# Cross-attention and MoE kernel: two score banks, weight pieces ahead of the attention product, router weights in one pass, a shorter block table, the last sums on three engines, and one unread product per slot

## The diff under test

Up to group 19 the scores use two banks, S_ps and G_ps[1], and TensorE computes those of group s + 2, not s + 1, at the start of slot s. In those slots the piece of folded weights stands ahead of the attention product, and the transposes of the next tile's x come one slot earlier. The maxima of the router are read from PSUM without a copy and kept for all tiles, and the weights of the two experts are computed once for all tiles near the end. The block table counts in rows in place of blocks and has fewer steps. After the last pair, y loads no longer wait for buffers; in six of the eight tiles VectorE adds the first row, ScalarE scales the second and GpSimd adds it; stores go out by the queue of SyncE. A partition now holds two consecutive tokens of each sequence, so that loads of x and stores move 1 KB runs and loads of y 2 KB runs (512 B and 1 KB before). In slots 1 to 19 and 32 to 41 TensorE does one more product of 256 columns whose result nothing reads.

```diff
-ROUND = 12582912.0
+ROUND_P = 1610612736.0
...
+    SHARED = [t for t in range(NT) if t % 4]
...
-    x_t = x.rearrange("(t b) (s p) d -> t p (b s) d", b=BT, p=P)
-    out_t = out.rearrange("(t b) (s p) d -> t p (b s) d", b=BT, p=P)
+    x_t = x.rearrange("(t b) (p s) d -> t p b s d", b=BT, p=P)
+    out_t = out.rearrange("(t b) (p s) d -> t p b s d", b=BT, p=P)
-    results_t = results.rearrange("(t k p a) d -> t p k a d", k=KT, p=P, a=2)
+    results_t = results.rearrange("(t b p n) d -> t p b n d", b=BT, p=P, n=4)
...
-        y_in = sb("y_in", [P, 4, KT, 2, D])
+        y_a = a_sb[:, :, :, :, :].rearrange("p n b h j -> p (n b h j)").rearrange("p (n k a d) -> p n k a d", k=KT, a=2, d=D)
+        y_b = sb("y_b", [P, 4, KT, 2, D])
+        def y_in(t):
+            return (y_a, y_b)[t // 4][:, t % 4, :, :, :]
...
             T_USES += [("r", s - F0)] if 0 <= s - F0 < PAIRS else []
-            T_USES += [("x", t + 1)] if k == 2 and t + 1 < NT else []
+            T_USES += [("x", t + 1)] if k == 1 and t + 1 < NT else []
+            T_USES += [PIECE[s]] if s in PIECE and s < F0 else []
             T_USES += [("x2", t - 1)] if k == 3 and 1 <= t <= NT else []
-            T_USES += [PIECE[s]] if s in PIECE else []
+            T_USES += [PIECE[s]] if s in PIECE and s >= F0 else []
         T_AT = {use: n for n, use in enumerate(T_USES)}
+        def S_of(g):
+            return G_ps[1] if g % 2 == 1 and g < F0 else S_ps
...
                 sp.wait_ge(S[f"y_saved{n}"], len(range(n, PAIRS, 3)) * 32)
+            sp.wait_ge(S["s_ready"], G)
             for t in range(NT):
-                if t >= 4:
-                    sp.wait_ge(S["sum_done"], t - 3)
-                sp.dma_start(y_in[:, t % 4, :, :, :], results_t[t]).then_inc(S[f"y_loaded{t % 4}"], 16)
+                sp.dma_start(y_in(t).rearrange("p (b s) a d -> p b (s a) d", b=BT), results_t[t]).then_inc(y_sem[t], 16)
+            for t in range(NT):
+                sp.wait_ge(out_sem[t], 1)
+                sp.dma_start(out_t[t], x_bs[:, t, :, :, :]).then_inc(S["stored"], 16)
...
-                wait(pe, "s_sub", g)
-                mm(S_ps[:, :], xT[:, t % 2, k * P:(k + 1) * P],
+                wait(pe, "s_sub", g if g > F0 else g - 1)
+                mm(S_of(g)[:, :], xT[:, t % 2, k * P:(k + 1) * P],
                    a_sb[:, t // 2 % 2, t % 2 * BT + k // 2, :, :].rearrange("p h j -> p (h j)"),
                    start=True, stop=True).then_inc(S["s_ready"], 1)
...
+            scores(1)
...
+            def keep_busy(ps):
+                mm(ps[:, 0:256], ident[:, :], wqT[:, 0:256], start=True, stop=True)
             for s in range(SLOTS):
                 t, k = divmod(s, KT)
-                if s + 1 < G:
+                if s + 2 < F0:
+                    scores(s + 2)
+                if F0 <= s + 1 < G:
                     scores(s + 1)
...
-                if k == 2 and t + 1 < NT:
+                if k == 1 and t + 1 < NT:
                     x_T(t + 1)
+                if s in PIECE and s < F0:
+                    piece(*PIECE[s])
                 if 1 <= s <= G:
                     attn(s - 1)
                 if k == 3 and 1 <= t <= NT:
                     x2_T(t - 1)
-                if s in PIECE:
+                if s in PIECE and s >= F0:
                     piece(*PIECE[s])
                 if 0 <= s - F0 - 2 < PAIRS:
                     down(s - F0 - 2)
+                if 1 <= s < F0:
+                    keep_busy(G_ps[0])
+                if G <= s < G + 10:
+                    keep_busy(S_ps)
...
-            def top_exp(t):
-                act.wait_ge(S["top_ready"], t + 1)
-                nc.scalar.activation(top_e[:, :, :], top_d[:, :, :], ACT.Exp).then_inc(S["top_exp"], 1)
+            def top_exp():
+                act.wait_ge(S["top_ready"], 1)
+                nc.scalar.activation(top_e[:, :, :, :], top_d[:, :, :, :], ACT.Exp).then_inc(S["top_exp"], 1)
...
-                if k == 1 and 2 <= t <= NT + 1:
-                    top_exp(t - 2)
...
-                if k == 2 and t + 1 < NT:
+                if k == 1 and t + 1 < NT:
                     xT_evac(t + 1)
+                if s in PIECE and s < F0:
+                    piece_evac(*PIECE[s])
                 if k == 3 and 1 <= t <= NT:
                     x2T_evac(t - 1)
-                if s in PIECE:
+                if s in PIECE and s >= F0:
                     piece_evac(*PIECE[s])
                 if k == 2 and 1 <= t <= NT:
                     norm2(t - 1)
-
-            for t in range(NT):
-                act.wait_ge(S["sum_done"], t + 1)
-                act.dma_start(out_t[t], x_all[:, t, :, :]).then_inc(S["stored"], 16)
+                if s == SLOTS - KT:
+                    top_exp()
+            act.wait_ge(S["w_step"], 4)
+            for t in SHARED:
+                act.wait_ge(y_sem[t], 16)
+                for k in range(KT):
+                    last = nc.scalar.mul(y_in(t)[:, k, 1, :], y_in(t)[:, k, 1, :], w_all[:, t, k, 1:2])
+                last.then_inc(S["y_scaled"], 1)
...
+            for n, t in enumerate(SHARED):
+                pool.wait_ge(S["y_scaled"], n + 1)
+                pool.wait_ge(S["sum_half"], n + 1)
+                gp.tensor_tensor(x_all[:, t, :, :], x_all[:, t, :, :], y_in(t)[:, :, 1, :], ALU.add).then_inc(out_sem[t], 1)
...
             def route_top(t):
-                at = t * 3
+                at = t * 2
+                lg = R_ps[:, 0:KT * E].rearrange("p (k e) -> p k e", e=E)
                 dve.wait_ge(S["lg_ready"], t + 1)
-                V.tensor_copy(lg[:, :, :], R_ps[:, 0:KT * E].rearrange("p (k e) -> p k e", e=E)).then_inc(S["route_step"], 1)
+                for k in range(KT):
+                    last = V.max(top[:, t, k, :], lg[:, k, :])
+                last.then_inc(S["route_step"], 1)
                 dve.wait_ge(S["route_step"], at + 1)
                 for k in range(KT):
-                    last = V.max(top[:, k, :], lg[:, k, :])
+                    last = V.max_index(top_at[:, k, :], top[:, t, k, :], lg[:, k, :])
                 last.then_inc(S["route_step"], 1)
-                dve.wait_ge(S["route_step"], at + 2)
-                wait(dve, "top_exp", t)
-                V.tensor_tensor(top_d[:, :, :], top[:, :, :], top[:, :, 0:1].to_broadcast([P, KT, 8]), ALU.subtract
-                                ).then_inc(S["top_ready"], 1)
-                for k in range(KT):
-                    last = V.max_index(top_at[:, k, :], top[:, k, :], lg[:, k, :])
-                last.then_inc(S["route_step"], 1)
...
-            def route_w(t):
-                at = t * 5
-                dve.wait_ge(S["top_exp"], t + 1)
-                V.tensor_reduce(den_a[:, :], top_e[:, :, :], AX_X, ALU.add)
-                V.tensor_tensor(den_b[:, :], top_e[:, :, 0], top_e[:, :, 1], ALU.add).then_inc(S["w_step"], 1)
-                dve.wait_ge(S["w_step"], at + 2)
-                V.scalar_tensor_tensor(den[:, :], den_a[:, :], NORM_EPS, den_b[:, :], ALU.mult, ALU.add).then_inc(S["w_step"], 1)
-                dve.wait_ge(S["w_step"], at + 3)
-                V.reciprocal(den_inv[:, :], den[:, :]).then_inc(S["w_step"], 1)
-                dve.wait_ge(S["w_step"], at + 4)
-                V.tensor_tensor(w_all[:, t, :, :], top_e[:, :, 0:2], den_inv[:, :].unsqueeze(2).to_broadcast([P, KT, 2]), ALU.mult
+            def weights_d():
+                V.tensor_tensor(top_d[:, :, :, :], top[:, :, :, :], top[:, :, :, 0:1].to_broadcast([P, NT, KT, 8]), ALU.subtract
+                                ).then_inc(S["top_ready"], 1)
+
+            def weights():
+                dve.wait_ge(S["top_exp"], 1)
+                V.tensor_reduce(den_a[:, :, :], top_e[:, :, :, :], AX_X, ALU.add)
+                V.tensor_tensor(den_b[:, :, :], top_e[:, :, :, 0], top_e[:, :, :, 1], ALU.add).then_inc(S["w_step"], 1)
+                dve.wait_ge(S["w_step"], 1)
+                V.scalar_tensor_tensor(den[:, :, :], den_a[:, :, :], NORM_EPS, den_b[:, :, :], ALU.mult, ALU.add).then_inc(S["w_step"], 1)
+                dve.wait_ge(S["w_step"], 2)
+                V.reciprocal(den_inv[:, :, :], den[:, :, :]).then_inc(S["w_step"], 1)
+                dve.wait_ge(S["w_step"], 3)
+                V.tensor_tensor(w_all[:, :, :, :], top_e[:, :, :, 0:2], den_inv[:, :, :].unsqueeze(3).to_broadcast([P, NT, KT, 2]), ALU.mult
                                 ).then_inc(S["w_step"], 1)
...
+                if t in STEPS:
+                    wait(dve, "table_step", (t - 1) * 8)
                 if t == NT - 1:
-                    V.tensor_tensor(pad_at[:, :], R_ps[0:1, 64 + KT * E:64 + (KT + 1) * E], base_raw[:, 0:E], ALU.add
-                                    ).then_inc(S["pads_ready"], 1)
-                if t in STEPS:
-                    wait(dve, "table_ready", 2 * (t - 1))
-                    V.tensor_copy(cnt[:, :], R_ps[0:1, 64 + KT * E:64 + (KT + 1) * E]).then_inc(S["cnt_ready"], 1)
```

(117 more changed lines are left out.)

10 lines of the change are left out of this document (3 added, 7 removed).

## The program it belongs to

```python
x = x + xattn(layernorm(x), ctx)       # x: 16 x 256 x 128, ctx: 16 x 64 x 96, 8 heads of 64, softmax over 64 keys
x = x + moe(layernorm(x))
# xattn: softmax(q k^T / 8) v, then @ Wout + bout
# moe: softmax router over 8 experts, the best 2 of each token, weights divided by their sum (+1e-8);
#      expert e: (silu(h @ Wg[e] + bg[e]) * (h @ Wu[e] + bu[e])) @ Wo[e] + bo[e], M = 256
```

## Where the time went without the edit

| | before |
|---|---|
| median of 3 runs | 359.2 us (356.22 to 363.17) |
| the profiled execution: its own time, its span | 354.83 us, 353.0 us |
| busy: TensorE, VectorE, ScalarE, GpSimd | 274.4, 215.0, 170.5, 202.9 us |
| chain that ended last: PE, DVE, issue, DMA, ACT, POOL, SP queue | 40, 19, 10, 9, 8, 5, 5% |
| granted clock of TensorE, 0 to 240, 240 to 280, 280 to 320 us | 1.00, 0.91, 1.00 |
| GpSimd, one 128x512 float32 operation on two SBUF operands (probs, L713) | 1.051 us |

### One profiled run, no edit

How to read it: one execution, slowest core, us unless ns; L and a number is a source line. 1 busy time by engine, 2 the same in 40 slices (tenths; PEclk the granted TensorE clock), 3 DMA queues, 4 the chain that set the end, 5 groups by cost and what they waited for, 6 DMA issues and landing times.

```text
span 353.0 us, 6405 instructions
## 1 busy us (share of the span) xinstructions
PE 274.4 (78%) x1440; PEld 187.9 (53%) x1440; DVE 215.0 (61%) x828; ACT 170.5 (48%) x325; POOL 202.9 (57%) x239
## 2 busy tenths in 40 slices
PE   4987887988778779989998977989577999994000
PEld 4754564655456546655665755666354667663000
DVE  0436776878797893878587676574523233332396
ACT  2244546364533657975979655655133354542000
POOL 4102666486848756456876687777777546456000
PEclk9999999999999999999999999999899899998555
DMA  7008795825040431240252132141333332110696
GB/s 192 17 0 209 198 205 156 226 69 130 30 104 24 110 92 42 59 114 30 68 127 70 33 112 69 48 124 58 88 109 98 95 88 79 32 35 24 209 305 200
DMA packets 49257, 35.99 MB, mean 102 GB/s; under 512 B 6626, under 2 KB 46200, under 8 KB 49221
## 3 DMA queue, kind: packets, MB, share of 16 engines
q1 hardware_dynamic: 40644, 25.05, 27.8%
q0 software_dynamic: 4352, 8.43, 7.6%
q10 hardware_dynamic: 4224, 2.10, 2.0%
HBM read 18.15 MB, written 11.64 MB: 84 GB/s over the span
## 4 chain that ended last, share of the span: by engine, by line
PE 40%; DVE 19%; issue 10%; DMA 9%; ACT 8%; POOL 5%; SPq 5%; DVEq 2%; POOLq 0%; ACTq 0%
PE G_ps L487 9%; PE O_ps L403 6%; PE Y_ps L506 4%; PE S_ps L380 4%; PE T_ps L497 3%; PE T_ps L367 3%; PE T_ps L370 3%; DMA b_sb<-bs 3%; DVE x_all L987 3%; DVE x_all L982 2%; POOL expert_rows_scratch L722 2%; PE T_ps L477 2%; POOL token_rows_scratch L739 2%; DMA expert_rows_scratch<-xn_b,slot 2%; SPq L247 2%
## 5 line engine op out<-in xcount | busy, mean ns | idle before, releaser
L739 POOL DMA_INDIRECT token_rows_scratch<-y_sb,xr x72 | 71.2, 988 | 35.5 <-issue 19.6
L487 PE MATMUL G_ps<-wgu,xrT 128*128 x144 | 71.4, 620 | 0.0
L713 POOL TENSOR_TENSOR probs<-probs,r_inv 128x512 f32<-128x512 f32 x32 | 33.6, 1051 | 45.4 <-DVE r_inv L829 45.0
L938 DVE TENSOR_TENSOR h_sb<-G_ps,g_act 128x256 f32<-128x256 f32 x72 | 29.0, 422 | 41.5 <-ACT g_act L616 41.3
L403 PE MATMUL O_ps<-b_sb,pT 128*128 128x128 f32 x256 | 36.1, 284 | 12.0 <-ACT pT L576 12.0
L506 PEld LDWEIGHTS Y_ps<-wo,hT 128*128 128x128 f32 x288 | 37.2, 192 | 14.9 <-issue 14.2
L621 ACT COPY hT<-T_ps 128x512 f32<-128x512 f32 x36 | 21.0, 584 | 49.6 <-PE T_ps L497 49.6
L403 PEld LDWEIGHTS O_ps<-b_sb,pT 128*128 128x128 f32 x256 | 31.2, 191 | 21.3 <-ACT pT L576 16.4
L948 DVE TENSOR_TENSOR y_sb<-Y_ps,bo_all 128x128 f32<-128x128 f32 x72 | 17.7, 286 | 36.8 <-issue 28.7
L506 PE MATMUL Y_ps<-wo,hT 128*128 x288 | 38.1, 275 | 1.1 <-DVE y_sb L948 1.1
L722 POOL DMA_INDIRECT expert_rows_scratch<-xn_a,slot x32 | 32.8, 1024 | 6.6 <-issue 6.3
(11 more groups left out here) (140 smaller groups left out, 449.4 us busy)
## 6 DMA issues: line engine op xcount, KB each, us to landing
xr<-expert_rows_scratch SPq DMA_DIRECT2D x72, 64.5 KB, 1.9
b_sb<-bs SPq DMA_DIRECT2D x32, 128.0 KB
y_in<-token_rows_scratch SPq DMA_DIRECT2D x8, 512.0 KB, 5.1
x_all<-in_x_dram SPq DMA_DIRECT2D x8, 256.0 KB, 4.4
xn_b<-xn_a SPq DMA_DIRECT2D x8, 256.0 KB, 2.7
out_dram<-x_all ACTq DMA_DIRECT2D x8, 256.0 KB, 4.3
token_rows_scratch<-y_sb,xr POOLq DMA_INDIRECT x72
wgu<-in_L_ffn_W_gate_dram SPq DMA_DIRECT2D x8, 128.0 KB, 3.3
```

What stands on the lines that cost most here:

```text
L487: mm(G_ps[i][:, :], xrT[:, j % 2, i * P:(i + 1) * P], wgu[:, bass.ds(expert[2 * j + i], 1), :].rearrange("p a m -> p (a m)"), start=True, ...
L713: gp.tensor_tensor(probs[:, g % 4, :, :], probs[:, g % 4, :, :], r_inv[:, g % 2, :].unsqueeze(2).to_broadcast([P, H, J]), ALU.mult).then_i ...
L739: gp.indirect_dma_start(results, bass.IndirectOffsetOnAxis(ap=xr[:, j % NXR, i, D:ROW].bitcast(U32), axis=0), y_sb[:, j % 3, i, :], None, ...
L938: V.tensor_tensor(h_sb[:, j % 2, i, :], G_ps[i][:, M:2 * M], g_act[:, i, :], ALU.mult).then_inc(S["h_done"], 1)
```

## Forecast, written ahead of the run

TensorE, already near 80% busy, was to become the bound in the attention slots; gains of 7 us there, 3 us in the mixed slots and 5 us in the tail, 15 us off 359.2, gave 344 us, range 335 to 352.

## Measured

Faster: a run takes 2.8% less time than it did.

The changed kernel takes 347.45 us (median of four runs, 346.47 to 348.56); the kernel before took 358.15 us (four runs, 356.22 to 363.17) beside it. The ratio is 0.972, with a 95% interval of 0.965 to 0.979: faster. Executions over 1.5% above the fastest of their kernel are left out of all ratios, which therefore are not the quotients of the medians; the traces with one score bank and without the unread products are of such executions. The two profiled executions took 348.56 and 354.83 us, 6.3 us apart, so the traces show a little over half of the 10.7 us between the medians; the kernel before spreads more from run to run.

A forecast was written before the change was run, and what follows sets the result against it.

The forecast's parts named there:

- The attention slots: About 31 to 130 us, some 5 us a slot: 7 us of gain counted, not the 30 us of waits.
- The wait of VectorE for scores: From about 31 to 130 us VectorE lost 20.2 us to scores not yet there; scores two groups ahead should mostly end it.
- the wait for the copy: TensorE's weight loads lost 16.4 us to ScalarE's copy of the transposed probabilities; the piece placed ahead fills it with due work.
- The unread products: Extra TensorE products nothing reads: about 0.43 us a slot, some 8 us over 19 slots, part falling into pauses.
- The late ten: Extra TensorE products nothing reads, from slot 32 on: they fall into waits for the lists; nothing counted.
- The mixed slots: Up to about 245 us: VectorE's smaller load is on the path only now and then, 3 us for three tiles.
- for the weights of a tile: VectorE's computation of the router's weights, taken as 1.65 us a tile, which the change removes from each tile.
- The tail: After the last pair of blocks: VectorE keeps 10 of 16 passes of 1.15 us; 5 us net gain if DMA keeps up.

## Looking back

### Why the prediction was right, and where its sum was off

The main cause of the gain is the order of TensorE's work in the attention slots: the piece of folded weights now stands between the transposes of the probabilities and the product that needs them, so TensorE works where it waited for ScalarE's copy. With the piece alone (and ScalarE's copy of it) put back behind that product, the kernel took 353.1 us, 0.997 of the kernel before on the same chip, where the changed kernel has 0.972; the stretch from the first scores to the first expert product went from 102.9 back to 109.8 us, and TensorE's matmuls waited 12.0 us for the copy, as they did before the change; as changed it was 2.6 us.

The prediction gave 344 us and a range of 335 to 352, and 347.45 was measured. Its direction held, and so did its mechanism in the attention slots; that of the tail did not. Of its 15 us, 10.7 came by the medians and 6.9 by the two traces from the first scores on. Point by point:

- **The attention slots, 7 us forecast.** 5.7 us came. The 7 was a judgement and no sum of rows, so that it came close is in part luck. The net hides two larger numbers: with the order of before and all else as changed the stretch from the first scores to the first expert product took 11.7 us more, and without the unread products 6.2 us less. The prediction said that TensorE would become the bound, and from 40 to 80 us it did: busy 19.76 of 20 us from 60 to 80 us, against 17.45 before. From 80 to 120 us it was busy 18.66 and 17.24 of 20.
- **The wait of VectorE for scores.** The prediction counted its 20.2 us and the wait for the copy as two sources of gain. The first was hardly a source by itself: with one score bank the wait was back at 17.3 us, and the kernel took 344.6 us, 0.970 of the kernel before, no different from two banks; the stretch was 1.7 us longer, 104.6 us. From 40 to 80 us TensorE was busy 19.7 of 20 us either way. With the piece behind the product the second bank is worth more: 1.028 of the kernel before without it and 0.997 with it, 114.6 and 109.8 us in that stretch, of which the granted clock, lower twice in the longer one, can be up to 3.4 us by its rows.
- **The unread products.** Forecast: 0.43 us each, some 8 us, part of it in pauses. Without them the stretch was 6.2 us shorter, 0.33 us for each of 19, of which the granted clock, which fell to 0.50 once in the changed kernel's stretch and not in this one, can be up to 1.7 us in all. The pauses did not take them up, and not only because the new order had filled the pauses: with the order of before, unread products and lighter routing, the stretch took 114.6 us, 6.0 more than in the kernel before, of which the clock can be up to 3.4. The old order without them, all else as changed, was not run. In these traces they brought no higher granted clock: the mean over the span is 0.94 with them and 0.94 without. The late ten, for which nothing was counted, moved nothing that shows (109.5 and 108.8 us from the last attention product to the last scatter).
- **The mixed slots (first expert product to last attention product), 3 us forecast.** 3.0 us came, but that is luck: the reason was read from a wrong row. The 1.65 us "for the weights of a tile" is one small operation that is 0.166 us in the median of its eight; that one ended with a GpSimd operation that had begun within it. The lighter routing matters by more than this row: with the routing of before and all else as changed, these slots took 91.0 us and not 85.5 (up to 3.4 of the 5.5 can be two falls of the granted clock that only the longer one has), and the kernel 350.5 us, 0.992 of the kernel before. Which of its operations matter is not shown.
- **The tail, 5 us forecast: this is the term that was mis-sized.** From the last scatter to the end it took 28.1 us, 1.4 us more than before. The prediction took six of 16 passes off VectorE at 1.15 us each, as if the three engines worked side by side. They did not: beside GpSimd's adds one VectorE pass took 4.16 us and not 1.14, and two of the six adds 3.07 us and not 1.3. VectorE's ten passes so took 13.9 us (324.8 to 338.65 us), 4.0 less than the 17.9 us that it needs alone for all 16, and not 6.9 less; then GpSimd still had 3.6 us of adds to do, to 342.2 us, where the prediction had counted one add of 1.05 us. In all the shared sums took 17.4 us. With the sums on VectorE alone, the end came 26.4 us after the last scatter, 1.7 us sooner than with the sums shared, and the kernel took 341.2 us, 0.969 of the kernel before. The loads were not what held the sums: after the first landing VectorE waited for none, before or after.

The Trainium skill, on the page "SBUF — State Buffer", section "SBUF: two separate sides", says that VectorE and GpSimd share a port pair under an exclusive lock, which a VectorE operation with two SBUF inputs takes against a GpSimd operation that reads SBUF, and that the other then fully blocks. The trace agrees: the passes have two inputs in SBUF, the stretched pass (3.0 us above its usual time) lies beside the first three adds, and both stretched adds (1.8 us above theirs) began while VectorE worked; the second ended at 339.8 us, 1.1 us, about an add's own time, after VectorE's last pass.

What stays open: of the 1.7 us that sharing costs, about 2 us come after the last sum (4.6 us from the last add to the end, 2.5 us from the last pass to the end when VectorE is alone, with the sums themselves 0.5 us shorter). In all profiles with shared sums the queue of SyncE shows a last wait of 2.2 us for TensorE's queue, and 0.2 us in the two without; why was not tried. Nor were the smaller table and the single weights pass separated from each other, and the earlier transposes of x and the longer runs of the loads of x were not undone by themselves.

### What to carry to other kernels

Before two waits of two engines are added up, ask which engine is the bound once one of them is gone: here work that was due anyway, put into TensorE's wait for a copy, gave the gain, and the other engine's wait then cost little. Filler work is to be priced as work on the path until a run shows that a pause takes it up: here 19 unread products cost 6.2 us where TensorE was the bound, and the kernel that had them with the old order, in which TensorE still waited, was 6.0 us longer in the same stretch than the kernel before, of which the clock can be up to 3.4. And passes moved from VectorE to GpSimd with operands in SBUF are to be priced together, from a stretch in which both run, not each from a row in which it ran alone.

### What was not expected of the hardware

In three of eight profiles the first four weight pieces took 3.77 us, in the others 5.70 to 7.14 us, which moves everything after them by up to 4 us and has nothing to do with the change. It goes with TensorE's clock: with the sums on VectorE alone (first line) the matmuls of these pieces took 379 ns from the start, in the changed kernel (second line) 634 ns in the median, and 379 ns from about 17.7 us on.

```profile
L381 PE MATMUL T_ps<-ctxT,m_w x17: 379/379/458, 12.0 to 24.0; 96*128 96x256 f32 x17
```

```profile
L381 PE MATMUL T_ps<-ctxT,m_w x16: 379/634/767, 13.7 to 19.2; 96*128 96x256 f32 x16
```

The views read a granted clock of 1.00 for this stretch in all profiles, but in the five the traces hold no record of it there: the first record, of full clock, begins at 17.2 to 19.5 us in them, and at 9.4 to 10.6 us, ahead of these pieces, in the three. The 1.00 that the tables show before that is no reading; that TensorE was at the lower level until then is inferred from the durations: in the fall of the clock at 114 us other matmuls of 256 columns also rose from 382 to at most 634 ns.

A VectorE operation on 128x8 elements, 0.166 us in the median, once took 1.65 us; it ended at 178.96 us, within 0.03 us of a GpSimd multiply of 1.08 us that had begun 0.54 us after it. No run shows the cause.
